# Graph attention: a quarter of the probabilities transposed by crossbar DMA instead of TensorE

## The diff under test

The first two of eight units of each row tile (1024 columns) are no longer transposed by TensorE. ScalarE writes their fp16 high part and VectorE their fp16 low part straight from `probs` in SBUF, each in one instruction over 1024 columns. Two crossbar DMAs from SyncE's queue (128 x 1024, 2 bytes, 256 KB each) transpose them within SBUF. They are mixed after the other six units, eight slots later than other units would be. adj is loaded in four DMAs of 1024 columns instead of one. The waits count six transposed units per tile. In the diff, `wait_low` and `wait_mixed` are the old waits with the new counts.

```diff
+TURNED = 2
+UNITS_T = UNITS - TURNED
 
 
...
+        turn_hi = sb("turn_hi", [P, 2, HALF], f16)
+        turn_lo = sb("turn_lo", [P, 2, HALF], f16)
+        turned_hi = sb("turned_hi", [P, 2, HALF // P, P], f16)
+        turned_lo = sb("turned_lo", [P, 2, HALF // P, P], f16)
...
+        TURN_HIGH_LAG = EXP_LAG + 1
+        TURN_LOW_LAG = EXP_LAG + 1
+        TURN_MIX_LAG = MIX_LAG + UNITS
+        Y_LAG = TURN_MIX_LAG + TURNED
+        OFFSET_LAG = 32
...
+            def load_adj(i, s, c):
+                cols = slice(HALF * c, HALF * c + HALF)
+                sp.dma_start(adj[:, s, cols], adj_tiles[:, bass.ds(i, 1), cols])\
+                    .then_inc(adj_loaded[s][c], 16)
+
+            def turn_high(i, s):
+                if not first(i, 2):
+                    sp.wait_ge(mixed, UNITS * i - UNITS)
+                    settled(sp)
+                sp.wait_ge(turn_high_ready, i + 1)
+                settled(sp)
+                sp.dma_start_transpose(turned_hi[:, s, :, :], turn_hi[:, s, :]).then_inc(high_turned[s], 16)
+
+            def turn_low(i, s):
+                if not first(i, 2):
+                    sp.wait_ge(mixed, UNITS * i - UNITS)
+                    settled(sp)
+                sp.wait_ge(turn_low_ready, i + 1)
+                settled(sp)
+                sp.dma_start_transpose(turned_lo[:, s, :, :], turn_lo[:, s, :]).then_inc(low_turned[s], 16)
+
...
                 for s in range(2):
                     i = 2 * j + s
-                    if exists(i) and not first(i, 2):
-                        sp.wait_ge(mask_ready, QUARTERS * i - QUARTERS)
-                        sp.dma_start(adj[:, s, :], adj_tiles[:, bass.ds(i, 1), :]).then_inc(adj_loaded[s], 16)
+                    for c in range(QUARTERS):
+                        if exists(i + 2):
+                            sp.wait_ge(mask_ready, QUARTERS * i + c + 1)
+                            settled(sp)
+                            load_adj(i + 2, s, c)
+                        if c == 2 and exists(i - 1):
+                            turn_high(i - 1, 1 - s)
+                    if exists(i - 1):
+                        turn_low(i - 1, 1 - s)
...
             def transposes(j, r):
                 off, g = back_t(j, r, T_LAG)
                 i = 2 * j + off
-                if not exists(i):
-                    return
-                if first(i) and g in (0, 2):
-                    pe.wait_ge(xT_split, 3 + g // 2)
-                    pe.wait_ge(xwT_split, 3 + g // 2)
+                if not exists(i) or g < TURNED:
+                    return
+                t = g - TURNED
+                if first(i) and t in (0, 2):
+                    pe.wait_ge(xT_split, 3 + t // 2)
+                    pe.wait_ge(xwT_split, 3 + t // 2)
                 if g % 2 == 0:
                     pe.wait_ge(probs_ready, QUARTERS * i + g // 2 + 1)
-                if g >= 3 or not first(i):
-                    pe.wait_ge(low_ready, UNITS * i + g - (2 if g >= 3 else 4 if g == 2 else 1))
+                wait_low(pe, i, t)
...
             def mix(j, r):
                 off, g = back_t(j, r, MIX_LAG)
                 i = 2 * j + off
-                if not exists(i) or g == 0:
-                    return
-                if g == 1:
-
-                    if not first(i):
-                        pe.wait_ge(y_ready, i)
-                    mix_unit(i, 0)
-                mix_unit(i, g)
+                if exists(i) and g > TURNED:
+                    if g == TURNED + 1:
+
+                        if not first(i):
+                            pe.wait_ge(y_ready, i)
+                        mix_unit(i, TURNED)
+                    mix_unit(i, g)
+                off, g = back(r, TURN_MIX_LAG)
+                i = 2 * j + off
+                if exists(i) and g < TURNED:
+                    mix_turned(i, off % 2, g)
+
+            def mix_block(m, hi, lo, begin, end):
+
+                nc.tensor.matmul(mixed_ps[:, 0:2 * D + 1], hi, xparts[:, m, 0:2 * D + 1], start=begin, stop=False,
+                                 skip_group_check=True)
+                return nc.tensor.matmul(mixed_ps[:, D:2 * D + 1], lo, xparts[:, m, D:2 * D + 1], start=False,
+                                        stop=end, skip_group_check=True)
 
...
+            def mix_turned(i, s, g):
+                if g == 0:
+                    pe.wait_ge(high_turned[s], 8 * (i - s) + 16)
+                    pe.wait_ge(low_turned[s], 8 * (i - s) + 16)
                 for k in range(BLOCKS):
                     m = g * BLOCKS + k
-                    hi = probT_hi[:, g % 4, P * k:P * k + P]
-                    lo = probT_lo[:, g % 4, P * k:P * k + P]
-
-                    nc.tensor.matmul(mixed_ps[:, 0:2 * D + 1], hi, xparts[:, m, 0:2 * D + 1], start=(m == 0),
-                                     stop=False, skip_group_check=True)
-                    last = nc.tensor.matmul(mixed_ps[:, D:2 * D + 1], lo, xparts[:, m, D:2 * D + 1], start=False,
-                                            stop=(m == TILES - 1), skip_group_check=True)
+                    last = mix_block(m, turned_hi[:, s, m, :], turned_lo[:, s, m, :],
+                                     False, g == TURNED - 1 and k == BLOCKS - 1)
...
+            def do_turn_high(j, r):
+                off, u = back(r, TURN_HIGH_LAG)
+                i = 2 * j + off
+                if u or not exists(i):
+                    return
+                s = off % 2
+                act.wait_ge(probs_ready, QUARTERS * i + 1)
+                if not first(i, 2):
+                    act.wait_ge(high_turned[s], 8 * (i - s))
+                    act.wait_ge(turn_low_ready, i - 1)
+                nc.scalar.activation(turn_hi[:, s, :], probs[:, s, 0:HALF], ACT.Copy,
+                                     scale=PROB_SCALE).then_inc(turn_high_ready, 1)
 
...
+            def do_turn_low(j, r):
+                off, u = back(r, TURN_LOW_LAG)
+                i = 2 * j + off
+                if u or not exists(i):
+                    return
+                s = off % 2
+                dve.wait_ge(turn_high_ready, i + 1)
+                if not first(i, 2):
+                    dve.wait_ge(low_turned[s], 8 * (i - s))
+                nc.vector.scalar_tensor_tensor(out=turn_lo[:, s, :], in0=probs[:, s, 0:HALF], scalar=PROB_SCALE,
+                                               in1=turn_hi[:, s, :], op0=ALU.mult, op1=ALU.subtract)\
+                    .then_inc(turn_low_ready, 1)
 
...
+                    if c:
+                        dve.wait_ge(transposed, UNITS_T * i - 2 * UNITS_T + 2 * c)
+                    else:
+                        dve.wait_ge(turn_low_ready, i - 1)
...
-                off, u = back(r, (MIX_LAG + 8, MIX_LAG + 8, MIX_LAG + 8, MIX_LAG + 9, MIX_LAG + 10, OFFSET_LAG)[step])
+                off, u = back(r, (Y_LAG, Y_LAG, Y_LAG, Y_LAG + 1, Y_LAG + 2, OFFSET_LAG)[step])
...
                     do_last_leaky(j, r)
+                    do_turn_low(j, r)
```

More of the change, by code:

```diff
@@ L141, in graph_attention @@
         xwT_split = sem("xwT_split")
-        adj_begun = [sem(f"adj_begun{s}") for s in range(2)]
         bias_ready = sem("bias_ready")
         passed = sem("passed")
-        adj_loaded = [sem(f"adj_loaded{s}") for s in range(2)]
+        adj_loaded = [[sem(f"adj_loaded{s}{c}") for c in range(QUARTERS)] for s in range(2)]
         mask_ready = sem("mask_ready")
@@ L157, in graph_attention @@
         probs_ready = sem("probs_ready")
+        turn_high_ready = sem("turn_high_ready")
+        turn_low_ready = sem("turn_low_ready")
+        high_turned = [sem(f"high_turned{s}") for s in range(2)]
+        low_turned = [sem(f"low_turned{s}") for s in range(2)]
         transposed = sem("transposed")
@@ L220, in first, with wait_low, wait_mixed @@
             return isinstance(tile, int) and tile < n
+        def wait_low(eng, i, t):
+            if t >= 3 or not first(i):
+                eng.wait_ge(low_ready, UNITS_T * i + t - 2)
+        def wait_mixed(eng, i, t):
+            if t >= 4:
+                eng.wait_ge(mixed, UNITS * i + t - 3)
+            elif not first(i):
+                eng.wait_ge(mixed, UNITS * i - UNITS + (t + 5 if t < 2 else t + 1))
         def over_pairs(eng, pair, peeled, drained=2):
@@ L254, in graph_attention @@
         MIX_LAG = T_LAG + 2
-        OFFSET_LAG = MIX_LAG + 16
+        TURN_HIGH_LAG = EXP_LAG + 1
[3 more added lines that the diff above has]
+        OFFSET_LAG = 32
         NORM_LAG = OFFSET_LAG
@@ L272, in _ @@
                 if c == 1:
[L273 to L276, removed]
+                    load_adj(0, 0, 0)
+                    load_adj(0, 0, 1)
+            load_adj(0, 0, 2)
+            load_adj(0, 0, 3)
+            for c in range(QUARTERS):
+                load_adj(1, 1, c)
             STORE_LAG = 5
@@ L291, in store @@
                 sp.wait_ge(norm_ready, k + 1)
+                settled(sp)
```

(64 more changed lines are left out.)

## What the kernel has to compute

```python
e = jnp.einsum('knd,md->knm', hidden[None] * W[:, None, :], hidden) + b[:, None, None]
e = leaky_relu(e, 0.2)
alpha = jnp.where(adj == 1, e[0], -9e15)        # 2, 3, 4 would take e[1], e[2], e[3]
alpha = softmax(alpha, axis=-1)
x = layernorm(x + alpha @ x)
```

## Baseline

| | before |
|---|---|
| time, median of 3 runs | 500.37 us (499.34 to 500.56) |
| the profiled execution | 499.57 us, span 497.7 us |
| busy: PE, PEld, DVE, ACT, POOL | 94%, 72%, 84%, 89%, 77% of the span |
| granted TensorE clock, mean | 0.996 |
| DMA | 71.52 MB, mean 144 GB/s |

### One profiled run, no edit

One profiled execution on the slowest core, in us unless ns is written; L12 is line 12 of the kernel. 1 busy time (PEld: TensorE's weight loads), 2 busy tenths in 40 slices (PEclk: granted clock), 3 DMA queues, 4 the chain that ended last, 5 costly groups with the idle time before them and its releaser, 6 DMA issues.

```text
span 497.7 us, 12917 instructions
## 1 busy us (share of the span) xinstructions
PE 467.0 (94%) x3891; PEld 358.0 (72%) x3891; DVE 419.0 (84%) x859; ACT 440.9 (89%) x559; POOL 382.6 (77%) x327
## 2 busy tenths in 40 slices
PE   5968899999999999999999999999999999999973
PEld 4435667777777777777777777777777777777763
DVE  3988878898888889989888898888888988888883
ACT  4777889999999999999999999999999999999982
POOL 1656878888789888888888888879888888898710
PEclk9999999999999999999999999999999999999998
DMA  7962334443334444433344444333444433330000
GB/s 229 365 250 63 127 157 171 175 173 107 117 134 170 174 169 174 157 121 101 147 174 174 169 174 154 103 124 146 174 174 169 174 134 120 120 153 5 6 7 16
DMA packets 14353, 71.52 MB, mean 144 GB/s; under 512 B 1792, under 2 KB 9984, under 8 KB 9984
## 3 DMA queue, kind: packets, MB, share of 16 engines
q1 hardware_dynamic: 13664, 71.31, 39.5%
q10 hardware_dynamic: 672, 0.00, 0.1%
HBM read 69.21 MB, written 2.10 MB: 143 GB/s over the span
## 4 chain that ended last, share of the span: by engine, by line
issue 47%; POOL 33%; PE 9%; DVE 3%; ACT 3%; POOLq 2%; DMA 2%; DVEq 0%; SPq 0%; ACTq 0%
POOL mask L330 18%; POOL probs L336 12%; PE work_ps L516 2%; PE work_ps L489 2%; DMA x<-in_x 2%; POOL var_eps L341 1%; PE work_ps L518 1%; DVE probs L835 1%; PE work_ps L411 1%; POOL row_max L353 1%; ACT probT_hi L675 1%; ACT probs L664 1%; ACT relu L646 1%; POOL rstd L344 1%; DVE probT_lo L788 1%
## 5 line engine op out<-in xcount | busy, mean ns | idle before, releaser
L336 POOL TENSOR_TENSOR probs<-probs,relu 128x1024 f32<-128x1024 f32 x93 | 220.3, 2369 | 68.2 <-ACT relu L646 66.2
L516 PE MATMUL work_ps<-xparts,probT_hi 128*128 128x257 f16 x1024 | 196.0, 274 | 5.8 <-DVE probT_lo L788 3.1
L788 DVE SCALAR_TENSOR_TENSOR probT_lo<-work_ps,probT_hi 128x512 f16<-128x512 f32 x256 | 175.1, 684 | 24.9 <-ACT probT_hi L675 19.5
L518 PE MATMUL work_ps<-xparts,probT_lo 128*128 128x129 f16 x1024 | 184.0, 218 | 0.0
L675 ACT ACTIVATE probT_hi<-work_ps 128x512 f16<-128x512 f32 x256 | 151.9, 593 | 27.1 <-PE work_ps L489 15.7
L489 PEld LDWEIGHTS work_ps<-ident,probs 128*128 128x128 f32 x1024 | 126.5, 140 | 54.1 <-issue 4.4
L489 PE MATMUL work_ps<-ident,probs 128*128 128x128 f32 x1024 | 153.6, 273 | 5.5 <-ACT probs L664 5.0
L330 POOL TENSOR_SCALAR mask<-adj 128x1024 bf16<-128x1024 int32 x128 | 135.9, 1063 | 17.7 <-DMA adj<-in_adj 15.3
L664 ACT ACTIVATE probs<-probs,shift 128x1024 f32<-128x1024 f32 x128 | 146.2, 1142 | 1.9 <-DVE shift L816 1.7
L646 ACT ACTIVATE relu<-probs,relu_bias 128x1024 f32<-128x1024 f32 x124 | 141.7, 1143 | 2.2 <-DVE chunk_max L835 1.5
L835 DVE CUSTOM_DVE_ANT_0 probs<-score_ps,mask,chunk_max 128x1024 f32<-128x1024 f32 x93 | 118.4, 1273 | 0.0
(11 more groups left out here) (66 smaller groups left out, 205.8 us busy)
## 6 DMA issues: line engine op xcount, KB each, us to landing
adj<-in_adj SPq DMA_DIRECT2D x30, 2048.0 KB, 7.7
adj<-in_adj SPq DMA_DIRECT2D x4, 1024.0 KB, 10.5
x<-in_x SPq DMA_DIRECT2D x4, 512.0 KB, 10.5
out<-normed SPq DMA_DIRECT2D x32, 64.0 KB, 1.5
w_col<-in_L_gnn_W ACTq DMA_DIRECT2D x1, 2.0 KB, 4.7
b_all<-in_L_gnn_b ACTq DMA_DIRECT2D x1, 2.0 KB, 7.2
```

Source lines behind the costliest of these rows:

```text
L336: nc.gpsimd.tensor_tensor(part, part, relu[:, c % 2, :], ALU.add).then_inc(leaky_ready, 1)
L516: nc.tensor.matmul(mixed_ps[:, 0:2 * D + 1], hi, xparts[:, m, 0:2 * D + 1], start=(m == 0), stop=False, skip_group_check=True)
L518: last = nc.tensor.matmul(mixed_ps[:, D:2 * D + 1], lo, xparts[:, m, D:2 * D + 1], start=False, stop=(m == TILES - 1), skip_group_check=True)
L788: nc.vector.scalar_tensor_tensor(out=probT_lo[:, g % 4, :], in0=trans_ps[:, g % 3, :], scalar=PROB_SCALE, in1=probT_hi[:, g % 4, :], op0=A ...
```

## Timing with the edit

The kernel now needs 4.6% more time.

The changed kernel took 523.12 us (median of 4 runs, 522.19 to 523.34) against 500.03 us for the kernel before in the same runs: a ratio of 1.0459, 95% interval 1.0439 to 1.0479. It is 23 us slower. The profiled execution took 522.92 us with a span of 521.1 us.

A forecast was written before the change was run, and what follows sets the result against it. The prediction took TensorE to bound the kernel: 0.88 us saved per tile less 0.4 us of waits, written as 0.46 us, times 31 tiles gave 14 us and 486 us, range 473 to 504 us.

The forecast's parts named there:

- TensorE sets the pace, and loses 0.88 us per tile: In the steady tiles, TensorE is the full engine; dropping two of eight transposing units saves 0.88 of 14.1 us per tile.
- full effect: Over about 31 tiles, the tile would fall to 13.3 us and 27 us would go; about half was expected.
- The new passes cost 0.4 us per tile by standing in one slot: On VectorE, 3.1 us of work in a 1.76 us slot, and delays on ScalarE, add 0.4 us of waits per tile.
- The sum: Per tile, TensorE's saving less the new passes' waits, written as 0.46 us, times 31 tiles: 14 us gained, 486 us.
- The crossbar transposes stay hidden: On the DMA queues, transposes have some nine slots, 15 us, to land, with DMA engines 44% busy; no cost expected.
- the strongest way to a slower kernel: Two slow crossbar transposes queue with the adjacency and set the pace: 15 us per tile, near 525 us; slower overall 0.26.

## Afterwards

### Why the prediction was wrong

It forecast 486 us, faster, and the kernel took 523.1 us against 500.0 us before.

The main cause: the change moved the tail of a row tile (division, y, layer norm) two slots later and the offset instruction of the layer norm (0.21 us on VectorE, from GpSimd's rstd) one slot, from the slots ahead of the last quarter's masking on VectorE to that masking's slot and after. The offset waits there 0.58 us for GpSimd's rstd, with the masking behind it and y behind the masking. TensorE's next mixing waits 0.51 us for y, and the delay goes by transposes, high part, relu and leaky part back to rstd. The tile's period rose from 14.26 to 15.03 us, with no engine full. Issuing the offset behind the masking, and changing nothing else, brought 523.1 us down to 502.3 us. Of the 37 us between forecast and measurement that is 21; the other 16, from 486 to 502.3 us, go to the waits beside the two new passes, which the forecast put too low (0.4 us per tile, where they cost 0.94). That this edit gives back 21 us is shown; that the delay travels by just these links is read from the trace, whose waits for rstd and for y stand once in each tile (and, with the new passes left out, that for the masking too). The kernel before with the offset in the same slot but its early tail took 492.7 us against 500.3 us, so the slot does harm only together with the late tail.

Point by point:

- **TensorE sets the pace, and loses 0.88 us per tile: right, but partly by luck in the total.** With the offset issued behind the masking and the new passes and crossbar transposes left out (two units mixed from other data), the period was 13.39 us against 14.26 us, 0.87 us less, and the kernel took 470.9 us; 27 us of full effect was forecast and 29 us came. But 0.2 us of the 14.26 us came from the kernel before waiting for rstd: with its offset one slot later it took 14.05 us per tile and 492.7 us. Against that the gain is 0.66 us per tile and 22 us.
- **The new passes cost 0.4 us per tile by standing in one slot: too small by more than half.** With the offset issued behind the masking, the kernel with them took 502.3 us, and without them and the crossbar transposes 470.9 us, 0.94 us per tile. That the transposes have little part in it is inferred: leaving them out of the changed kernel gave 523.9 us, no gain, but it was not tried with the offset moved. VectorE's pass of 1.22 us and the last leaky part of up to 1.62 us stand ahead of a masking for which TensorE waits 0.36 us. The sum had the length of the pass right but let most of the lump vanish in slack that VectorE has only two slots later, where it idled 1.68 us. How the 0.94 us divide between ScalarE's pass and VectorE's no run shows. Already this mis-sized term takes the whole forecast gain: 0.88 less 0.94 is nothing. (The sum wrote 0.46 us for 0.88 less 0.4, which is 0.48 us; the slip is under 1 us in the time.)
- **Tail and offset were left out of the sum: the step that failed.** The diff shows both lags changed, and the prediction does not mention them, which puts them at nothing. Their instructions are tiny (0.21 us for the offset, 0.35 us for y), but VectorE works in order, and the offset's wait holds up the masking and y behind it. Together the two moves cost the 21 us that came back when the offset was issued behind the masking.
- **The crossbar transposes stay hidden: right; as the strongest way to a slower kernel, wrong.** The forecast had them hidden, and they were. Its rival put them at 7.5 us each and the kernel at 525 us. The time came out close to that, for another reason: the transposes land in 3.7 and 5.5 us, and without them the kernel took 523.9 us. A number that fits does not confirm its mechanism.

The two costs do not add up. From 470.9 us, the misplaced offset alone makes 509.4 us, the passes alone 502.3 us, and both together 523.1 us, not 541 us. The likely reason, not shown, is that while VectorE is held by the one, the other is partly hidden.

### What to carry to other kernels

When a change shifts the fixed lags of a pipeline, list for each engine that works in order what now stands directly behind every instruction that waits on another engine, however small it is; a wait that cost little before can close a loop across engines. Here the loop showed in the profile as a longer period with every engine less busy than before and the same few waits once per tile. And price a new pass by the longest run of instructions that it makes ahead of one that the pacing engine waits for, not by the engine's average slack.

### What the runs showed of the hardware

- **A crossbar transpose takes far more DMA time per byte than a plain load.** From 60 to 420 us the DMA share was 0.77 with the transposes and 0.46 without, at a period of 15.03 us: 0.31 x 15.03 = 4.7 us of all sixteen engines for 2 x 256 KB, about 9 us per MB, where the rest (2.1 MB of adjacency and 64 KB of output) took 0.46 x 15.03 = 6.9 us, about 3.2 us per MB. The Trainium skill, "Advanced Engine Details and Errata", section "X-Bar Transpose (TRN2)", says that such transposes are as fast as regular DMAs; this trace doesn't agree, by a factor of nearly three. SyncE spent 1.25 us on issuing each, against 0.34 us for a plain DMA.
- **VectorE and GpSimd hold each other up on some instructions.** GpSimd's first leaky part takes 2.71 us where the new pass of VectorE overlaps its start (the pass runs from 274.58 to 275.80, the leaky part starts at 275.30), and 2.36 us with the pass (and the crossbar transposes) left out; it is 2.71 us without the crossbar transposes too, so the DMA is not the cause. With the offset instruction issued behind the masking, the last leaky part on VectorE starts (219.67) while GpSimd makes a mask (219.16 to 220.22) and takes 1.62 us instead of 1.19 us. The Trainium skill, "SBUF — State Buffer", section "SBUF: two separate sides", says that VectorE instructions with two SBUF inputs and GpSimd instructions that read SBUF share a pair of ports, which the first to start holds for its whole instruction. The trace agrees in which of the two is held up: the later one is lengthened by 0.35 and 0.43 us, somewhat less than the 0.50 and 0.55 us for which the two overlap in the records.
